# Attention outputs and maxima moved by DMA instead of being turned on TensorE

### Which function is being tuned?

```python
q = split_heads(jnp.einsum('bgc,oc->bgo', x, Wq))
k = split_heads(jnp.einsum('bgc,oc->bgo', x, Wk))
v = split_heads(jnp.einsum('bgc,oc->bgo', x, Wv))
attn = jnp.einsum('bhqd,bhkd->bhqk', q, k) * scale
attn = jax.nn.softmax(attn, axis=-1)
o = jnp.einsum('bhqk,bhkd->bhqd', attn, v)
o = o.transpose(0, 2, 1, 3).reshape(B, G, C)
out = jnp.einsum('bgc,oc->bgo', o, Wp) + bp
```

### Which lines change?

Raw outputs [128, 512] of a head are stored to DRAM as they are. The denominators' row is loaded back as [128, 16], inverted on VectorE, stored again, and read back broadcast over a head's 16 rows; the output rows are loaded straight into the transposed layout that the product needs, and GpSimd multiplies both, eight heads at a time. The "out" and "turn" steps are gone. The maximum's product takes tokens t, t + 16, t + 32, ... as its 128 rows, so that each partition holds 16 neighbouring maxima, and these go to their row by DMA without being turned; the "top" step is gone. V is loaded per head by DMA, not per batch and then copied by GpSimd. The maximum runs 18 half tiles further ahead in place of 12.

```diff
-    AHEAD = 12
+    AHEAD = 18
-    TOP_AFTER = 3
+    PRODUCT_AT, PRODUCT_EVERY = 9, 3
+    STATS_AFTER = 2
...
-            def load_v(b):
-                sp.dma_start(v_all[:, :, :], v_rows[b].rearrange("(t p) d -> p t d", p=P)).then_inc(v_loaded, 16)
+            def load_v(n):
+                if n >= 2:
+                    pv_summed.ready(sp, (n - 1) * TB - 1)
+                hd = n % H
+                sp.dma_start(vh[:, n % 2, :, 0:HD], v_rows[n // H].rearrange("(t p) d -> p t d", p=P)[:, :, hd * HD:(hd + 1) * HD]
+                             ).then_inc(v_loaded[n % 2], 16)
...
             def load_top(n):
-                top_kept.ready(sp, n)
+                top_paired.ready(sp, n)
                 for i in range(2):
-                    sp.dma_start(qs[ROWS + i:ROWS + i + 1, n % RING, :].rearrange("a (t n) -> a t n", t=TB),
-                                 topT[i * TB:(i + 1) * TB, n % 2, :]).then_inc(top_in, 16)
+                    sp.dma_start(qs[ROWS + i:ROWS + i + 1, n % RING, :].rearrange("a (p t) -> a p t", t=TB),
+                                 top_pair[:, n % 2, i, :]).then_inc(top_in, 16)
+
+            def store_out(n):
+                o_copied.ready(sp, n)
+                sp.dma_start(o_rows[n], o_raw[:, n % 2, :]).then_inc(o_stored, 16)
+
+            def load_out(n):
+                rows = o_rows[n].rearrange("(q r) t -> r q t", q=GB)
+                sp.wait_ge(o_stored, (n + 1) * 16)
+                sp.dma_start(den[:, :], rows[HD].rearrange("q (a j) -> q a j", j=TB)).then_inc(den_loaded, 16)
+                den_inverted.ready(sp, n)
+                sp.dma_start(den_rows[n].rearrange("(p j) -> p j", j=TB), rden[:, :]).then_inc(den_stored, 16)
+                at = (n % (H // C)) * HD
...
+                sp.dma_start(oT[at:at + HD, (n % H) // (H // C), :].rearrange("p (q t) -> p q t", q=GB), rows[0:HD]
+                             ).then_inc(o_loaded, 16)
+                sp.wait_ge(den_stored, (n + 1) * 16)
+                sp.dma_start(over[at:at + HD, :], den_rows[n:n + 1].broadcast_to([HD, N])).then_inc(o_loaded, 16)
...
             for n in range(HEADS):
+                if n >= 1:
+                    store_out(n - 1)
+                    load_out(n - 1)
                 if n + 3 < HEADS:
                     load_max(n + 3)
                 if n + 1 < HEADS:
                     load_top(n + 1)
                 if n + 2 < HEADS:
                     load_scores(n + 2)
-                if n % H == H - 2 and n + 2 < HEADS:
-                    vh_ready.ready(sp, n + 1)
-                    load_v(n // H + 1)
+                    load_v(n + 2)
+            store_out(HEADS - 1)
+            load_out(HEADS - 1)
...
+            def invert(n):
+                dve.wait_ge(den_loaded, (n + 1) * 16)
+                den_inverted.done(dve.reciprocal(rden[:, :], den[:, :]))
...
             for g in range(SLOTS):
-                for one in BESIDE[g]:
+                for one in WIDE[g]:
                     step(*one)
+                if g >= TB and g % TB == 4:
+                    invert(g // TB - 1)
+                for tile in STATS[g]:
+                    step_read.ready(dve, NUMBER["product", tile // TB, (tile % TB) // GT])
+                    tile_stats(order, core, [tile])
...
+            def normalise(half):
+                pool.wait_ge(o_loaded, (half + 1) * (H // C) * 32)
+                for q in range(GB):
+                    some = oT[:, half % C, q * GN:(q + 1) * GN]
+                    o_normed.done(pool.tensor_tensor(some, some, over[:, q * GN:(q + 1) * GN], ALU.mult))
...
-                        ins = pe.matmul(slot[:, q, :], qm[a:a + MROWS, n % RING, t * P:(t + 1) * P],
+                        every = qm[a:a + MROWS, n % RING, :].rearrange("r (p t) -> r t p", t=TB)
+                        ins = pe.matmul(slot[:, q, :], every[:, t, :],
                                         km[a:a + MROWS, n % RING, key:key + GN], start=True, stop=True)
```

More of the change, by code:

```diff
@@ L1058, in attention1 @@
     nc, d = core.nc, core.dram
+    o_rows = nc.dram_tensor("o_rows", (B * H, P, GN), F32, kind="Internal").ap()
+    den_rows = nc.dram_tensor("den_rows", (B * H, N), F32, kind="Internal").ap()
     HEADS = B * H
@@ L1064, in attention1 @@
     HALVES = 2 * TB
-    AHEAD = 12
+    AHEAD = 18
     PROLOGUE = HALVES + AHEAD
-    TOP_AFTER = 3
     S_BANKS = 3
+    PRODUCT_AT, PRODUCT_EVERY = 9, 3
+    STATS_AFTER = 2
     def plan():
-        beside = [[] for _ in range(SLOTS)]
+        wide, stats = ([[] for _ in range(SLOTS)] for _ in range(2))
         for k in range(PROLOGUE, HEADS * HALVES):
[L1075 to L1079, removed]
+            wide[(k - PROLOGUE) // 2].append(("max", k // HALVES, k % HALVES))
         for b in range(B - 1):
             for j in range(GB):
-                for i, kind in enumerate(("turn", "product")):
-                    beside[(b + 1) * H * TB + 2 + 2 * j + i].append((kind, b * H + H - 1, j))
+                at = (b + 1) * H * TB + PRODUCT_AT + PRODUCT_EVERY * j
+                wide[at].append(("product", b, j))
+                for i in range(GT):
+                    stats[at + STATS_AFTER + i].append(b * TB + j * GT + i)
         first = [("max", k // HALVES, k % HALVES) for k in range(PROLOGUE)]
[L1085 to L1090, removed]
+        last = [("product", B - 1, j) for j in range(GB)]
+        return first, wide, stats, last
+    FIRST, WIDE, STATS, LAST_STEPS = plan()
+    NUMBER = {step: i for i, step in enumerate(FIRST + sum(WIDE, []) + LAST_STEPS)}
+    UNITS = [("score", g, q) for g in range(SLOTS) for q in range(GB)]
+    UNIT = {unit: u for u, unit in enumerate(UNITS)}
     with ExitStack() as ctx:
@@ L1098, in attention1 @@
         bp_row, bp3 = sb("bp_row", [3, D]), sb("bp3", [3, B, D], BF16)
-        v_all = sb("v_all", [P, TB, D])
         qs = sb("qs", [P, RING, N], BF16)
@@ L1106, in attention1 @@
         top = sb("top", [P, TB])
[L1107 to L1110, removed]
+        top_pair = sb("top_pair", [P, 2, 2, TB], BF16)
+        o_raw = sb("o_raw", [P, 2, GN])
+        den = sb("den", [P, TB])
         rden = sb("rden", [P, TB])
-        oT = sb("oT", [P, GT, C, P])
+        oT = sb("oT", [P, C, N])
+        over = sb("over", [P, N])
         prob = sb("prob", [P, 2, GB, GN])
[L1114 to L1120, removed]
+        bp_all, bp_hi, bp_rest = sb("bp_all", [3, B, D]), sb("bp_hi", [3, B, D], BF16), sb("bp_rest", [3, B, D])
+        loaded, o_sem, ready, gated, top_in, o_stored, den_loaded, den_stored, o_loaded, var_ready, std_ready = (
+            sem(n) for n in ("loaded", "order", "ready", "gated", "top_in", "o_stored", "den_loaded", "den_stored", "o_loaded",
+                             "var_ready", "std_ready"))
         s_loaded = [sem(f"s_loaded{r}") for r in range(RING)]
         m_loaded = [sem(f"m_loaded{r}") for r in range(RING)]
-        vh_ready, step_filled, step_read, top_ready, top_paired, top_kept, scores, probs, pv_summed, o_copied = (
-            tiles(n) for n in ("vh_ready", "step_filled", "step_read", "top_ready", "top_paired", "top_kept", "scores", "probs",
-                               "pv_summed", "o_copied"))
+        v_loaded = [sem(f"v_loaded{r}") for r in range(2)]
+        step_filled, step_read, top_ready, top_paired, units_in, units_out, pv_summed, o_copied, den_inverted, o_normed = (
+            tiles(n) for n in ("step_filled", "step_read", "top_ready", "top_paired", "units_in", "units_out", "pv_summed",
+                               "o_copied", "den_inverted", "o_normed"))
         ps = core.ps
@@ L1143, in load_scores @@
                 if n >= RING:
-                    scores.ready(sp, (n - RING) * TB * GB + TB * GB - 1)
+                    units_in.ready(sp, UNIT["score", (n - RING) * TB + TB - 1, GB - 1])
                 q, k = part(0, n), part(1, n)
@@ L1164, in load_top @@
             def load_top(n):
-                top_kept.ready(sp, n)
+                top_paired.ready(sp, n)
                 for i in range(2):
-                    sp.dma_start(qs[ROWS + i:ROWS + i + 1, n % RING, :].rearrange("a (t n) -> a t n", t=TB),
-                                 topT[i * TB:(i + 1) * TB, n % 2, :]).then_inc(top_in, 16)
+                    sp.dma_start(qs[ROWS + i:ROWS + i + 1, n % RING, :].rearrange("a (p t) -> a p t", t=TB),
[10 more added lines that the diff above has]
+                at = (n % (H // C)) * HD
+                if n >= H // C:
+                    o_normed.ready(sp, (n // (H // C)) * GB - 1)
+                if n >= H:
+                    step_filled.ready(sp, NUMBER["product", n // H - 1, GB - 1])
+                sp.dma_start(oT[at:at + HD, (n % H) // (H // C), :].rearrange("p (q t) -> p q t", q=GB), rows[0:HD]
+                             ).then_inc(o_loaded, 16)
+                sp.wait_ge(den_stored, (n + 1) * 16)
+                sp.dma_start(over[at:at + HD, :], den_rows[n:n + 1].broadcast_to([HD, N])).then_inc(o_loaded, 16)
```

(103 more changed lines are left out.)

### Where does the old version spend its time?

How to read it: one execution, slowest core, us unless ns; L and a number is a source line. 1 busy time by engine, 2 the same in 40 slices (tenths; PEclk the granted TensorE clock), 3 DMA queues, 4 the chain that set the end, 5 groups by cost and what they waited for, 6 DMA issues and landing times. The chain is left out here.

```text
span 4687.7 us, 63522 instructions
## 1 busy us (share of the span) xinstructions
PE 4159.2 (89%) x21692; PEld 1489.3 (32%) x21692; DVE 3784.1 (81%) x4823; ACT 2937.6 (63%) x5561; POOL 526.5 (11%) x656
## 2 busy tenths in 40 slices
PE   7776659789999999999999999999999998499999
PEld 4544225322222232222223222223222222255555
DVE  6766775688888878888887888887888883799998
ACT  4433657467777757777775777775777776233333
POOL 1222324200000000000000000000000000133332
PEclk9887669889999999999999999999999999699999
DMA  3000004511101111111020011111110100000000
GB/s 109 0 1 0 0 7 165 163 34 35 39 32 40 34 47 35 35 35 38 31 59 26 32 39 34 35 36 44 35 38 31 41 28 7 20 15 14 14 15 15
DMA packets 102809, 171.05 MB, mean 36 GB/s; under 512 B 16635, under 2 KB 76801, under 8 KB 102532
## 3 DMA queue, kind: packets, MB, share of 16 engines
q1 hardware_dynamic: 102532, 167.54, 11.0%
HBM read 125.02 MB, written 41.94 MB: 36 GB/s over the span
## 5 line engine op out<-in xcount | busy, mean ns | idle before, releaser
L1203 DVE TENSOR_REDUCE a_halves<-ps 128x1 f32<-128x1024 f32 x2048 | 2422.1, 1220 | 433.7 <-PE ps L1320 430.7
L1297 ACT ACTIVATE a_prob<-ps 128x512 f32<-128x512 f32 x4096 | 2214.6, 599 | 795.8 <-PE ps L1353 695.7
L1353 PE MATMUL ps<-a_qs,a_ks 98*128 98x512 bf16 x4096 | 1263.2, 385 | 17.3 <-ACT a_prob L1297 5.0
L1364 PE MATMUL ps<-a_prob,a_vh 128*32 128x512 f32 x8192 | 1091.9, 605 | 0.7 <-ACT a_prob L1297 0.7
L1320 PE MATMUL ps<-a_km,a_qm 48*128 48x512 bf16 x4096 | 676.5, 389 | 166.4 <-DVE a_halves L1203 141.4
L1353 PEld LDWEIGHTS ps<-a_qs,a_ks 98*128 98x128 bf16 x4096 | 325.4, 97 | 1295.0 <-ACT a_prob L1297 947.2
L1676 PE MATMUL ps<-f_w_gu,f_xT 128*128 128x512 f32 (+1 forms) x768 | 331.7, 569 | 32.3 <-ACT f_xT L1521 32.3
L1320 PEld LDWEIGHTS ps<-a_km,a_qm 48*128 48x128 bf16 x4096 | 177.3, 93 | 553.9 <-DVE a_halves L1203 277.2
L1364 PEld LDWEIGHTS ps<-a_prob,a_vh 128*32 128x32 f32 x8192 | 161.3, 108 | 412.9 <-issue 411.1
L1267 POOL CAST a_top_hi<-a_top 128x16 bf16<-128x16 f32 x64 | 12.6, 197 | 1957.0 <-DVE a_top L1207 1957.0
L1540 ACT ACTIVATE f_hT<-ps 128x512 f32<-128x512 f32 x64 | 38.2, 597 | 284.1 <-PE ps L1687 284.1
(11 more groups left out here) (205 smaller groups left out, 3697.6 us busy)
## 6 DMA issues: line engine op xcount, KB each, us to landing
qk_parts<-p_parts SPq DMA_DIRECT2D x64, 384.0 KB, 2.9
a_qm<-qk_parts SPq DMA_DIRECT2D x128, 128.0 KB
a_km<-qk_parts SPq DMA_DIRECT2D x128, 128.0 KB
a_qs<-qk_parts SPq DMA_DIRECT2D x64, 192.0 KB
a_ks<-qk_parts SPq DMA_DIRECT2D x64, 192.0 KB
x<-in_L_attn_x SPq DMA_DIRECT2D x4, 2048.0 KB, 14.8
v_rows<-p_v SPq DMA_DIRECT2D x16, 512.0 KB, 3.8
a_qm<-qk_parts SPq DMA_DIRECT2D x128, 64.0 KB
```

Of the source, the lines that this page charges most:

```text
L1203: ins = dve.tensor_reduce(halves[:, n % 2, index // 2, index % 2:index % 2 + 1], wide, AX_X, ALU.max)
L1297: probs.done(act.activation(prob[:, t % 2, q, :], ps[:, m % S_BANKS, :], ACT.Exp, scale=0.25))
L1353: scores.done(pe.matmul(ps[:, m % S_BANKS, :], ks[0:ROWS + 2, n % RING, t * P:(t + 1) * P], qs[0:ROWS + 2, n % RING, q * GN:(q + 1) * GN], ...
L1364: ins = pe.matmul(ps[32 * q:32 * q + 32, 3, :], vh[:, n % 2, t, :], prob[:, t % 2, q, :], start=(t == 0), stop=(t == TB - 1))
```

### What were the times without the change?

| what | value |
| --- | --- |
| median of 3 executions | 4686.04 us (4680.25 to 4688.05) |
| profiled execution | 4689.49 us, span 4687.7 us |
| TensorE (PE) busy | 4159.2 us, 89% |
| VectorE (DVE) busy | 3784.1 us, 81% |
| ScalarE (ACT) busy | 2937.6 us, 63% |
| GpSimd (POOL) busy | 526.5 us, 11% |
| DMA | 171.05 MB, 36 GB/s over the span |
| maximum's reductions, 2048 | 1220 ns each |
| exponentials, 4096 | 599 ns each |

### Faster or slower?

Change in run time: -2.7%.

The changed kernel took 4561.74 us (median of 4, 4552.06 to 4569.72) against 4687.05 us before: a ratio of 0.9733 with a 95% interval of 0.9708 to 0.9759.

What follows compares the result with a forecast made beforehand. TensorE was taken to set the head loop's pace, stopping when VectorE waits for denominators. 4686 − 165 + 422 = 4943 us; since the wait was only estimated, the forecast was 4900 us, range 4520 to 5040.

Steps and rivals of the forecast that it cites:

- The saving: Head loop: of 4.7 us per head not in plain slots, a little over half saved, 2.6 us, about 165 us over 63 heads.
- a cost that the forecast named: Maximum's product: weight loads picking every sixteenth token; 0.1 us more per slot would add 100 us, no row showing one.
- the arrival of the denominators: One SP queue in the head loop: denominators come back 24 us after the first score load, for inversion after slot 4.
- V's pieces: SP queue ahead of the raw store: 2048 pieces, 128 per engine at 50 ns, estimated at 6.4 us.
- VectorE's own arrival: Head loop: VectorE ends the reduction closing slot 4 at 17.3 us after the first score load, then waits 6.7 us.
- The forecast's own other side: V's small pieces and store pass beside the score loads, denominators there by slot 4: 4520 us; chance of faster 0.34.
- One reading of the old trace: Score loads' traffic in the old kernel: last 8 us at 52 to 62 GB/s, a tenth of DMA engines busy.
- The mechanism of that wait: Head loop: VectorE waits for denominators, TensorE fills both buffers and stops too; 63 × 6.7 = 422 us lost.
- The tail: After the head loop: its turns go, four DMA round trips come, taken as even.

### Why was the prediction wrong?

The forecast was 4900 us, slower, by two terms: 165 us saved by dropping the turns, 422 us lost because VectorE would wait 6.7 us per head for the denominators. The kernel took 4561.74 us against 4687.05.

**The main cause of the measured time is that the outputs are no longer turned on TensorE.** With the outputs sent through DRAM and the maxima still turned on TensorE, the kernel took 4591.6 us, 98 us of the 125. The turn of a head's outputs is 0.66 us of TensorE's work, but it took a place in the two shared slots, and its slot lasted 4.11 us; in the changed kernel the same slot of a head lasts 2.68. About 28 of the 98 us lie at the three batch ends, where the turns back went and the products were spread out at the same time. The maxima's own part is the rest: put into the old kernel with the longer lead of 18 half tiles, it took 4657.0 us, 32 us less. The two add to 130, so the parts hardly interact beyond that lead. A turn costs the same where the maxima's was left in: the product of 0.28 us makes TensorE wait 1.11 us for VectorE in the next slot, and that slot takes 4.1 us in place of 2.6.

**The saving came out near its size, in part by luck.** 2.6 us per head were forecast as saved, 165 us. The raw-output copies moved from 46.76 to 44.64 us apart, 134 us, and 10 us of waits at the inversion are inside that: 144 without them. This is net of a cost that the forecast named, at 100 us if it came, but left out of its sum: weight loads over every sixteenth token take 142 ns in place of 93. With contiguous ones the changed kernel took 4506.0 us, so they take back about 50 us. The turns themselves are worth more than was guessed, and the two misses nearly cancel.

**The step that failed is the arrival of the denominators.** It was put at 24 us after a head's first score load: 12.8 us until the score loads' traffic ended, 6.4 for V's pieces (50 ns each) and 4.8 for the store and the load back; no row showed the 50 ns or the 4.8. In the head that was read after the change they were there at 18.4 us: 14.4 until the last piece of the score loads, 0.9 more until V's last piece, 3.1 for the store (1.0) and the load back (2.1). Over 60 heads the medians are 14.0, 14.9 and 18.1 us from the first score load. So the term that was mis-sized most is V's. Its small pieces do not all stand in line behind the score loads: 1664 of the 2048 are gone 2.5 us after V's load was issued, and only the last 256, the share of two engines, go when the score loads end. With V loaded twice per head the wait grew by about 1 us, 8 ns a piece for the 128 pieces of an engine, not 50. VectorE's own arrival was forecast at 17.3 us and was 18.0. The two times thus almost meet: the wait is 0.39 us in that head and 10.0 us in the head loop, in place of 422.

The forecast's own other side, that V's pieces and the store pass beside the score loads and only the saving remains, comes close to what happened. V's pieces did so in the main; the store did not, since SyncE took 10.2 us to issue it and its pieces came last. One reading of the old trace was off without weight: the score loads' traffic ran at 52 to 62 GB/s for its last 5 us, not 8.

**The mechanism of that wait was right**, and only its size was off: with V loaded twice the waits in the head loop grew from 10 to 71 us and the kernel by 71 us, in one execution. In a head where VectorE waited 2.83 us at the inversion, TensorE stood still for 2.81 us. TensorE does stop for VectorE there.

**The tail was called even** and came out 8 us shorter from the last copy to the end: four DMA round trips came, but the four turns and copies, which alternated with the products, went. No run splits these 8 us.

On the few busy engines: the Trainium skill, page DMA: Bandwidth & Descriptors, section Rules for kernel authors, says that an access whose outermost dimension is a small count, such as a broadcast of two or three copies, runs on at most that many engines. The traces agree: the score loads, with outer counts of 2 and 3, end in a tail of one or two tenths of the engines at 49 to 62 GB/s.

### What carries over to other kernels?

A small step in a rotation of buffers that two engines share costs the place it takes there, not its own duration: look at the next wait on that rotation. Before a queue of DMAs is priced as a sum, ask which of the 16 engines each one occupies; a transfer over all engines ends with the most loaded one, and small pieces ahead of it may be nearly free. When data that an engine turned is moved by DMA instead, check how early it must now be issued: here the lead decided between no gain and 32 us.

### What did the runs show of the hardware?

- A weight load of 48 x 128 bf16 that takes every sixteenth element takes 142 ns, a contiguous one 93. The Trainium skill, page Advanced Engine Details and Errata, section Memory Cachelines, says that accesses to SBUF pay a penalty when each falls on another 16-byte line; the step here is 32 bytes and the traces agree.
- The DMA that SyncE issues after V's load of 2048 pieces holds it for long: the store's issue took 9.8 us in the median, V's own 0.42. With a second V load in between, that one took 9.5 us in the median and the store 1.0. What it waits for is not shown.
- Where TensorE stood still for 2.81 us behind the inversion, in the run with V loaded twice, its granted clock fell from 1.00 (2.4 GHz) to 0.50 (1.2 GHz) for about 7 us, and three score products took 1.46 us in place of 0.82.
